# Full-array products for the turned logits and the flag sums of an attention-and-experts kernel

## The chip, the cores and the metric

One core of a Trainium2 chip runs the whole program. The metric is the device time of that core in microseconds. The engines are named as in the profile: PE is TensorE's matmul (PEld its weight load), DVE is VectorE, ACT is ScalarE, POOL is GpSimd, SP is SyncE.

## The reference

The input `x` has 4 batches of 256 rows with 256 columns. Two blocks follow each other, both with a residual:

```
sim = einsum(Q, K) / (sqrt(d) * H)
threshold = top_k(sim, 76)[0][:, :, -1:]
A = sigmoid(sim) * (sim >= threshold)
A = (A + A^T) * 0.5
x = x + (1 - gamma) * layernorm(x) + gamma * A

n = layernorm(x)
probs = softmax(n @ gate_w)
score, idx = top_k(probs, 2)            (8 experts, scores normalised)
combine = sum(score * onehot(idx)) * alpha
h = gelu(n @ fc1_w[e] + fc1_b[e])
y = h @ fc2_w[e] + fc2_b[e]
x = x + sum over e of combine[e] * y
```

## The kernel before

The rows of a batch lie on two tiles of 128 partitions, and the 256 hidden columns in two chunks. The first stage computes the similarities of all four batches and the attention of batch 0. Then comes a loop over 32 steps (4 batches of 8 experts): `up(s)` is twelve products (L470) from the normalised rows to the hidden layer of one expert, `down(s)` is twelve (L492) back, two steps later. Each number is split in a high and a low part in fp32r, which is why there are twelve. The order of each engine is written out by hand, and engines wait for each other by semaphores. The attention of batch b + 1 is worked on while the experts of batch b run.

Between the twelves PE has small steps. These matter here:

- `gate` (L423), at expert 0: four products with a stationary block of 16 columns (high and low part of the gate's weights for 8 experts). They leave the logits turned, 16 rows by 256, in the PSUM bank `p_g`. ACT copies them into `logits_t` (L651).
- `turn_logits` (L431), at expert 1 of batch 0 and expert 2 of the others: two transposes of 16 rows by 128 columns, back into `p_g`. They wait for ACT's copy. DVE then finds the two best experts (`top2`) and the combination weights `comb` (`combine`, L1077).
- `sum_missed` (L371): DVE guesses the threshold of the attention's top 76, and flags (L907, L909) the rows whose count lies outside the window that is searched. A product of the flags with a column of ones, into `p_a`, tells whether any row missed; if so, DVE searches everything again. It stands in the first stage for batch 0 and at expert 2 of batches 0 to 2 for the next one. There it follows the turn (in batches 1 and 2) or a twelve (in batch 0).
- `transpose_masked` (L401), four transposes of 128 by 128 at expert 5; `transpose_xn` (L413), four at expert 7; `bias_sums` (L444), two products at expert 7.

`warm` is a bf16 block of ones of 128 by 256, which DVE sets first of all and which `keep_warm` (L376) multiplies by itself where PE would stand. DVE sums an expert's result with its weight in `add_expert` (L1119); the down products of step s wait for the sum of step s - 2. In `p_g` the turned logits, their transposes, and two scratch areas of `combine` (`PICKED`, `WEIGHT`) lie side by side.

```
LOGITS_T = p_g[0:2 * EXPERTS, 0:N]
LOGIT_PARTS = p_g[:, N:N + TILES * 2 * EXPERTS].rearrange(...)
nc.tensor.matmul(p_a[0:1, 0:2 * TILES], ones[:], missed[:], start=True, stop=True)
last = nc.tensor.transpose(LOGIT_PARTS[:, t].rearrange("p j e -> p (j e)"),
                           logits_t[:, t * P:(t + 1) * P],
                           ident_sb[0:2 * EXPERTS, 0:2 * EXPERTS])
```

Of the kernel before, what the change touches and what calls it, by code (L numbers as in the profile page):

```python
# [13 lines left out]
P = 128  # L14
ALU = mybir.AluOpType
ACT = mybir.ActivationFunctionType
# [5 lines left out]
BF16 = mybir.dt.bfloat16  # L22
# [37 lines left out]
def xattn_moe_program(nc, x, attn, small, w, b2, out):  # L60
# [5 lines left out]
    EXPERTS = w.shape[1]  # L66
    N = HID
    BATCHES = TOKENS // N
    TILES = N // P
# [13 lines left out]
    with ExitStack() as ctx:  # L83
        def sb(name, shape, dt=F32):
            return ctx.enter_context(nc.sbuf_tensor(name, shape, dt))

        def bank(name):
            return ctx.enter_context(nc.psum_tensor(name, [P, 512], F32))

        def sem(name):  # L90
            return ctx.enter_context(nc.semaphore(name))
# [7 lines left out]
        at = 0  # L99
        for name, width in small_columns(EXPERTS, CH):  # L100
            cut[name] = small_sb[:, at:at + width]
            at += width
        gamma_sb, alpha_sb, ident_sb, iota_sb, above_sb, split_sb = (
            cut[n] for n in ("gamma", "alpha", "identity", "expert", "above", "split"))
# [29 lines left out]
        guess = sb("guess", [P, TILES])  # L134
        above = sb("above", [P, TILES, N])
        count = sb("count", [P, TILES])
        missed = sb("missed", [P, 2 * TILES])
        ones = sb("ones", [P, 1])
        any_missed = sb("any_missed", [1, BATCHES])
        left = sb("left", [P, TILES, N])  # L140
        top = sb("top", [P, TILES, WINDOW])
# [17 lines left out]
        warm = sb("warm", [P, N], BF16)  # L159
# [3 lines left out]
        xt_lo = sb("xt_lo", [P, 2, CH, N], F32R)  # L163

        logits = sb("logits", [P, TILES, EXPERTS])
        logits_t = sb("logits_t", [2 * EXPERTS, N])
        best = sb("best", [P, TILES, 8])
        best_at = sb("best_at", [P, TILES, 8], U32)
        best_f = sb("best_f", [P, TILES, 2])
# [19 lines left out]
        p_a = bank("p_a")  # L189
# [6 lines left out]
        p_g = bank("p_g")  # L196
# [38 lines left out]
        missed_sum = sem("missed_sum")  # L235
# [23 lines left out]
        xt_lo_ready = sem("xt_lo_ready")  # L259
        gate_hi_ready = sem("gate_hi_ready")  # L260
        gate_lo_ready = sem("gate_lo_ready")
        logits_t_ready = sem("logits_t_ready")
        logits_t_copied = sem("logits_t_copied")
        logits_ready = sem("logits_ready")
# [3 lines left out]
        comb_ready = sem("comb_ready")  # L268
# [10 lines left out]
        const_set = sem("const_set")  # L279
# [13 lines left out]
        block = ctx.enter_context(nc.Block())  # L293

        LOGITS_T = p_g[0:2 * EXPERTS, 0:N]
        LOGIT_PARTS = p_g[:, N:N + TILES * 2 * EXPERTS].rearrange("p (t j e) -> p t j e", t=TILES, j=2)
        at = N + TILES * 2 * EXPERTS
        PICKED = p_g[:, at:at + TILES * 2 * EXPERTS].rearrange("p (t j e) -> p t j e", t=TILES, j=2)
        at += TILES * 2 * EXPERTS
        WEIGHT = p_g[:, at:at + TILES * EXPERTS].rearrange("p (t e) -> p t e", t=TILES)  # L300
# [44 lines left out]
        def _(pe):  # L345
# [17 lines left out]
            def sum_missed(b):  # L363

                pe.wait_ge(missed_ready, b + 1)
                if b == 0:
                    pe.wait_ge(u_copied, TILES)
                    pe.wait_ge(const_set, 2)
                else:
                    pe.wait_ge(xt_lo_ready, b * CH)  # L370
                nc.tensor.matmul(p_a[0:1, 0:2 * TILES], ones[:], missed[:], start=True, stop=True).then_inc(missed_sum, 1)  # L371

            def keep_warm(products):

# [43 lines left out]
            def gate(b):  # L418

                if b == 0:  # L420
                    pe.wait_ge(gate_lo_ready, 1)
                for n, (v, k) in enumerate((v, k) for v in (xt_hi, xt_lo) for k in range(CH)):
                    last = nc.tensor.matmul(LOGITS_T, gate_parts[:, k].rearrange("p j e -> p (j e)"),  # L423
                                            v[:, b % 2, k, :], start=n == 0, stop=n == 2 * CH - 1)
                last.then_inc(logits_t_ready, 1)

            def turn_logits(b):

                pe.wait_ge(logits_t_copied, b + 1)
                for t in range(TILES):  # L430
                    last = nc.tensor.transpose(LOGIT_PARTS[:, t].rearrange("p j e -> p (j e)"),  # L431
                                               logits_t[:, t * P:(t + 1) * P],
                                               ident_sb[0:2 * EXPERTS, 0:2 * EXPERTS])
                last.then_inc(logits_ready, 1)

            def bias_sums(b):
# [66 lines left out]
            for s in range(STEPS + LAG):  # L503
                b, e = divmod(s, EXPERTS)
# [19 lines left out]
        def _(act):  # L524
# [39 lines left out]
            def sigmoid(b):  # L564

                nc.scalar.activation(half[:, b], sim[:, b], ACT.Tanh, scale=0.5).then_inc(sig_th, 1)
                act.wait_ge(sig_th, b + 1)
                if b == 0:
                    act.wait_ge(gam_ready, 1)
                nc.scalar.activation(half[:, b], half[:, b], ACT.Identity, scale=gam[:, 1:2],  # L570
                                     bias=gam[:, 1:2]).then_inc(sig_ready, 1)

            def weight_neg(e):
                if e in POOL_HI:
                    act.wait_ge(w_hi_early, POOL_HI.index(e) + 1)
                else:
                    act.wait_ge(w_hi_in[CAST_IN.index(e)], 16)
                nc.scalar.activation(w_lo[:, e], w_hi[:, e], ACT.Copy, scale=-1.0).then_inc(w_neg_ready, 1)  # L578

            def xt_hi_of(b):  # L580
                if b >= 2:
                    act.wait_ge(h_ready, (b - 1) * EXPERTS)
                for k in range(CH):
                    act.wait_ge(xn_t, b * CH + k + 1)
                    nc.scalar.activation(xt_hi[:, b % 2, k], XT_BANKS[k][:, 0:N], ACT.Copy).then_inc(xt_hi_ready, 1)

            def gelu(s):
                b, e = divmod(s, EXPERTS)
                act.wait_ge(h_ready, s + 1)
                if s >= 2:  # L590
                    act.wait_ge(h_lo_ready, s - 1)
                for c in range(CH):
                    last = nc.scalar.activation(h_act[:, s % 2, c], tiled(p_h[s % 2])[:, c, :], ACT.Gelu,  # L593
                                                bias=b1_sb[:, e, c:c + 1])
                last.then_inc(h_act_ready, 1)

            def hidden_hi(s):
                act.wait_ge(h_act_ready, s + 1)
                if s > LAG:
                    act.wait_ge(y_ready, s - LAG)  # L600
                nc.scalar.activation(h_hi[:, s % (LAG + 1)], h_act[:, s % 2], ACT.Copy).then_inc(h_hi_ready, 1)  # L601

            def base(b):

                act.wait_ge(ln1_mul, b + 1)
                for t in range(TILES):
                    last = nc.scalar.activation(x_sb[:, b, t], x_sb[:, b, t], ACT.Identity,
                                                scale=mul1[:, b, t:t + 1], bias=add1[:, b, t:t + 1])
                last.then_inc(base_ready, 1)
# [33 lines left out]
            for s in range(STEPS):  # L643
                b, e = divmod(s, EXPERTS)
                more = b + 1 < BATCHES
                if e == 7 and more:
                    xt_hi_of(b + 1)
                gelu(s)
                if e == 0:
                    act.wait_ge(logits_t_ready, b + 1)  # L650
                    nc.scalar.activation(logits_t[:], LOGITS_T, ACT.Copy).then_inc(logits_t_copied, 1)  # L651
                hidden_hi(s)
                if e == (2 if b else 1):

                    act.wait_ge(gap_ready, b + 1)
                    nc.scalar.activation(gap_th[:], gap[:], ACT.Tanh, scale=0.5).then_inc(gap_th_ready, 1)
                if s < 2:
                    weight_neg(6 + s)
                if s == 3:
                    act.wait_ge(b2_in, 16)  # L660
                    nc.scalar.activation(b2_hi[:], b2_sb[:], ACT.Copy).then_inc(b2_hi_ready, 1)
                if e == 2 and more:
                    sigmoid(b + 1)
                if e == 3 and more:
                    base(b + 1)
                if e == 5:
                    comb_parts_of(b)
                if e == 4 and b + 2 < BATCHES:
                    spread_of(b + 2)
                if e == 6 and b + 2 < BATCHES:  # L670
                    signs_of(b + 2)
                if e == 7 and b + 2 < BATCHES:
                    signs_again_of(b + 2)

        @block.gpsimd
        def _(pool):
# [64 lines left out]
                                        ALU.mult).then_inc(comb_own_ready, 1)  # L741

            nc.gpsimd.memset(neg_half[:], -0.5).then_inc(const_set, 1)
            nc.gpsimd.memset(ones[:], 1.0).then_inc(const_set, 1)
            pool.wait_ge(const_set, 2)
            nc.gpsimd.memset(comb_rows[:], 0.0).then_inc(rows_cleared, 1)
            nc.gpsimd.memset(b2_parts[:].bitcast(F32), 0.0).then_inc(rows_cleared, 1)
            pool.wait_ge(x_in[0], 16)
            weight_cast_in(3)
            rstd(veps1, rstd1, 0, ln1_veps, ln1_rstd)  # L750
# [22 lines left out]
            for s in range(STEPS):  # L773
                b, e = divmod(s, EXPERTS)
# [17 lines left out]
        def _(dve):  # L792
# [248 lines left out]
            def top2(b):  # L1041

                dve.wait_ge(logits_ready, b + 1)
                step(nc.vector.tensor_reduce(logits[:], LOGIT_PARTS.rearrange("p t j e -> p t e j"), AX.X, ALU.add))
                settle()
# [226 lines left out]
```

## Time and profile before

| | us |
|---|---|
| median of 3 runs (lowest, highest) | 126.23 (126.17, 127.64) |
| the profiled execution's own time | 126.11 |
| its span in the trace | 124.3 |
| PE busy | 116.6 |
| DVE busy | 95.4 |
| ACT busy | 83.5 |
| POOL busy | 73.5 |

The span runs from the first instruction to the last; the 1.8 us between it and the time lie around the program. Times in rows are microseconds from the span's start. The chain of waits is followed back from the last instruction: a piece stands there with the time by which it moved the end, so the pieces of an engine that never waits are its pace, not the length of its instructions. "x12" is the count of instructions in a piece.

### The profile page before, as it was taken

How to read it: one execution, taken by the hardware profiler on the slowest of the kernel's cores; microseconds unless marked ns; L12 is line 12 of the kernel's file. 1: busy time of each engine (PE TensorE's matmuls, PEld its weight loads, DVE VectorE, ACT ScalarE, POOL GpSimd, SP SyncE). 2: the span in 40 equal slices, each digit the busy share in tenths (PEclk: the TensorE clock that was granted, in tenths of full speed). 3: DMA queues.
4: the chain of work that ended last, by engine and by line, in shares of the span. 5: the costliest groups of instructions: out<-in, count | busy, mean ns of one | idle time of the engine just before them, and what ended most of it. 6: DMA issues, size and time to landing. Idle time of an engine off the chain costs nothing.

```text
span 124.3 us, 2784 instructions
## 1 busy us (share of the span) xinstructions
PE 116.6 (94%) x894; PEld 108.1 (87%) x894; DVE 95.4 (77%) x412; ACT 83.5 (67%) x208; POOL 73.5 (59%) x91
## 2 busy tenths in 40 slices
PE   6987995899999999999999999999999999999990
PEld 3633663799999999999999999999999999999990
DVE  0088898989999989999997899999857239622581
ACT  4288798799996795498857955985546454556500
POOL 2089998759899725646694356476843444844400
PEclk9999999999999999999999999999999999999999
DMA  1999969999993000020000000200000002000002
GB/s 55 198 343 405 374 146 217 224 285 160 191 203 74 4 0 0 3 90 3 0 0 0 5 0 3 84 3 5 0 0 0 5 3 81 3 0 5 0 0 84
DMA packets 3488, 10.12 MB, mean 81 GB/s; under 512 B 432, under 2 KB 976, under 8 KB 3472
## 3 DMA queue, kind: packets, MB, share of 16 engines
q0 software_dynamic: 1584, 5.77, 20.5%
q1 hardware_dynamic: 1888, 4.16, 10.3%
q8 instruction: 7, 0.11, 0.4%
q14 instruction: 9, 0.07, 0.2%
HBM read 8.81 MB, written 1.05 MB: 79 GB/s over the span
## 4 chain that ended last, share of the span: by engine, by line
PE 82%; DVE 9%; POOL 3%; issue 2%; ACT 1%; DVEq 0%
PE p_h L470 37%; PE p_y L492 35%; PE p_y L376 2%; DVE acc L1119 2%; PE p_g L423 2%; DVE top L938 1%; PE p_a L401 1%; POOL w_lo L695 1%; PE p_s L360 1%; PE p_x L413 1%; POOL rstd L680 1%; PE p_s L444 1%; PE p_g L431 1%; ACT act_waste L561 1%; DVE above L898 1%
## 5 line engine op out<-in xcount | busy, mean ns | idle before, releaser
L716 POOL TENSOR_TENSOR h_lo<-h_act,h_hi 128x512 fp32r<-128x512 f32 x31 | 40.2, 1299 | 30.4 <-ACT h_hi L601 26.8
L593 ACT ACTIVATE h_act<-p_h,small_sb 128x256 f32<-128x256 f32 x64 | 26.7, 469 | 23.6 <-PE p_h L470 23.4
L470 PE MATMUL p_h<-xt_hi,w_hi 128*128 128x256 f32 x128 | 33.0, 281 | 0.1
L1119 DVE SCALAR_TENSOR_TENSOR acc<-p_y,comb,acc 128x256 f32<-128x256 f32 x55 | 23.9, 475 | 11.9 <-PE p_y L492 11.5
L470 PE MATMUL p_h<-xt_hi,w_lo 128*128 128x256 f32 x128 | 32.8, 279 | 0.0
L492 PE MATMUL p_y<-w_hi,h_hi 128*128 128x256 f32 x126 | 25.7, 285 | 0.0
L470 PE MATMUL p_h<-xt_lo,w_hi 128*128 128x256 f32 x128 | 25.3, 280 | 0.0
L492 PE MATMUL p_y<-w_lo,h_hi 128*128 128x256 f32 x126 | 25.0, 279 | 0.0
L492 PE MATMUL p_y<-w_hi,h_lo 128*128 128x256 f32 x126 | 25.0, 280 | 0.0
L470 PEld LDWEIGHTS p_h<-xt_hi,w_hi 128*128 128x128 f32 x128 | 24.0, 188 | 0.4 <-issue 0.4
L470 PEld LDWEIGHTS p_h<-xt_hi,w_lo 128*128 128x128 f32 x128 | 24.1, 188 | 0.0
L601 ACT ACTIVATE h_hi<-h_act 128x512 fp32r<-128x512 f32 x32 | 20.2, 631 | 0.9
L492 PEld LDWEIGHTS p_y<-w_hi,h_hi 128*128 128x128 f32 x126 | 19.2, 188 | 0.2
L470 PEld LDWEIGHTS p_h<-xt_lo,w_hi 128*128 128x128 f32 x128 | 19.4, 188 | 0.0
L492 PEld LDWEIGHTS p_y<-w_lo,h_hi 128*128 128x128 f32 x126 | 19.2, 188 | 0.0
L492 PEld LDWEIGHTS p_y<-w_hi,h_lo 128*128 128x128 f32 x126 | 19.2, 188 | 0.0
L680 POOL TENSOR_TENSOR rstd<-veps,neg_half 128x2 f32<-128x2 f32 x8 | 6.6, 830 | 0.2 <-DVE veps L807 0.2
L795 DVE BATCH_NORM_STATS2 stats<-x_sb 128x6 f32<-128x256 f32 x8 | 3.0, 415 | 4.8 <-DMA x_sb<-x 4.8
L578 ACT ACTIVATE w_lo<-w_hi 128x1024 fp32r<-128x1024 f32 x6 | 6.2, 1049 | 0.6 <-POOL w_hi L684 0.6
L687 POOL DMA_DIRECT2D w_hi<-w x5 | 3.7, 736 | 4.9 <-DMA x_sb<-x 4.9
L938 DVE MAX8 top<-left 128x8 f32<-128x256 f32 x16 | 5.9, 408 | 0.4 <-DVE left L943 0.4
L376 PE MATMUL p_y<-warm 128*128 128x256 bf16 x26 | 4.9, 357 | 1.2 <-DVE warm L1131 1.2
(148 smaller groups left out, 191.4 us busy)
## 6 DMA issues: line engine op xcount, KB each, us to landing
w_lo<-w POOLq DMA_DIRECT2D x6, 512.0 KB, 5.9
w_hi<-w POOLq DMA_DIRECT2D x5, 512.0 KB, 7.8
w_sb<-w SPq DMA_DIRECT2D x3, 512.0 KB, 6.4
x_sb<-x SPq DMA_DIRECT2D x1, 768.0 KB, 9.5
out<-acc SPq DMA_DIRECT2D x3, 256.0 KB, 2.5
x_sb<-x SPq DMA_DIRECT2D x1, 256.0 KB, 4.6
out<-acc SPq DMA_DIRECT2D x2, 128.0 KB, 2.0
attn_sb<-attn SPq DMA_DIRECT2D x1, 192.0 KB, 5.2
```

The lines of the kernel that those rows point to most:

```text
L376: nc.tensor.matmul(p_y[1][:, 0:N], warm[:, 0:P], warm[:], start=True, stop=True)
L470: last = nc.tensor.matmul(tiled(p_h[s % 2])[:, c, :], w_[:, e, 0, k, c * P:(c + 1) * P], v[:, b % 2, k, :], start=n == 0, stop=n == len(pr ...
L492: last = nc.tensor.matmul(dst, v[:, s % (LAG + 1), k, t * P:(t + 1) * P], w_[:, e, 1, k, :], start=n == 0, stop=n == len(trio) - 1)
L578: nc.scalar.activation(w_lo[:, e], w_hi[:, e], ACT.Copy, scale=-1.0).then_inc(w_neg_ready, 1)
L593: last = nc.scalar.activation(h_act[:, s % 2, c], tiled(p_h[s % 2])[:, c, :], ACT.Gelu, bias=b1_sb[:, e, c:c + 1])
L601: nc.scalar.activation(h_hi[:, s % (LAG + 1)], h_act[:, s % 2], ACT.Copy).then_inc(h_hi_ready, 1)
L680: nc.gpsimd.tensor_tensor(rs[:, b, :], veps[:, b, :], neg_half[:], ALU.pow).then_inc(ready, 1)
L687: nc.gpsimd.dma_start(w_hi[:, e], w[:, e].bitcast(F32R)).then_inc(w_hi_in[CAST_IN.index(e)], 16)
L716: nc.gpsimd.tensor_tensor(h_lo[:, s % (LAG + 1)], h_act[:, s % 2], h_hi[:, s % (LAG + 1)], ALU.subtract).then_inc(h_lo_ready, 1)
L795: nc.vector.bn_stats(stats[:, t, :], x_sb[:, b, t]).then_inc(ln1_stats, 1)
L938: step_of_tile(nc.vector.max(top[:, t, 8 * r:8 * r + 8], left[:, t]))
L1119: last = nc.vector.scalar_tensor_tensor(acc[:, b % 2, t], tiled(y_bank(s, t))[:, t, :], comb[:, b, t, e:e + 1], so_far, ALU.mult, ALU.add)
```

## The change

The turn of the logits uses the full array: `logits_t` has 128 partitions, of which the rows from 16 on are set to zero once by POOL, and each transpose has 128 rows and the whole identity, and writes 128 columns of `p_g`. The results lie where the turned logits were, so `PICKED` and `WEIGHT` move up, and the gate of a later batch waits until the combination weights of the batch before are made. The flags are bf16, and the column of ones is replaced by the first 128 columns of `warm`, so that the sum is left on all 128 partitions; DVE reads the first as before. A small spacer keeps the layout of SBUF.

```diff
-        missed = sb("missed", [P, 2 * TILES])
-        ones = sb("ones", [P, 1])
+        missed = sb("missed", [P, 2 * TILES], BF16)
+        sb("spacer", [P, 8])
...
-        logits_t = sb("logits_t", [2 * EXPERTS, N])
+        logits_t = sb("logits_t", [P, N])
...
-        LOGIT_PARTS = p_g[:, N:N + TILES * 2 * EXPERTS].rearrange("p (t j e) -> p t j e", t=TILES, j=2)
-        at = N + TILES * 2 * EXPERTS
+        LOGIT_PARTS = p_g[:, 0:N].rearrange("p (t n) -> p t n", t=TILES)[:, :, 0:2 * EXPERTS].rearrange(
+            "p t (j e) -> p t j e", j=2)
+        at = N
...
-                    pe.wait_ge(const_set, 2)
...
-                nc.tensor.matmul(p_a[0:1, 0:2 * TILES], ones[:], missed[:], start=True, stop=True).then_inc(missed_sum, 1)
+                nc.tensor.matmul(p_a[:, 0:2 * TILES], warm[:, 0:P], missed[:], start=True, stop=True).then_inc(missed_sum, 1)
...
+                else:
+                    pe.wait_ge(comb_ready, b)
...
-                    last = nc.tensor.transpose(LOGIT_PARTS[:, t].rearrange("p j e -> p (j e)"),
-                                               logits_t[:, t * P:(t + 1) * P],
-                                               ident_sb[0:2 * EXPERTS, 0:2 * EXPERTS])
+                    last = nc.tensor.transpose(p_g[:, t * P:(t + 1) * P], logits_t[:, t * P:(t + 1) * P], ident_sb)
...
-                    nc.scalar.activation(logits_t[:], LOGITS_T, ACT.Copy).then_inc(logits_t_copied, 1)
+                    act.wait_ge(logits_cleared, 1)
+                    nc.scalar.activation(logits_t[0:2 * EXPERTS], LOGITS_T, ACT.Copy).then_inc(logits_t_copied, 1)
...
-            nc.gpsimd.memset(ones[:], 1.0).then_inc(const_set, 1)
-            pool.wait_ge(const_set, 2)
+            pool.wait_ge(const_set, 1)
...
+            nc.gpsimd.memset(logits_t[:], 0.0).then_inc(logits_cleared, 1)
```

No instruction changes its place on PE, but three steps change their form or their waits. This is PE at expert 2 of batch 1, before: the end of the up products, the turn (L431), the sum of flags (L371) and the first down products.

```order
L470 MATMUL p_h<-xt_hi,w_lo 128x256
L470 MATMUL p_h<-xt_lo,w_hi 128x256 x2
L431 MATMUL p_g<-small_sb,logits_t 128x16 [waits logits_t_copied]
L431 MATMUL p_g<-small_sb,logits_t 128x16
L371 MATMUL p_a<-missed,ones 1x4 [waits xt_lo_ready,missed_ready]
L492 MATMUL p_y<-w_hi,h_hi 128x256 [waits y_added,h_hi_ready]
```

The same place with the change, where the lines are L434 and L372:

```order
L471 MATMUL p_h<-xt_hi,w_lo 128x256
L471 MATMUL p_h<-xt_lo,w_hi 128x256 x2
L434 MATMUL p_g<-small_sb,logits_t 128x128 [waits logits_t_copied]
L434 MATMUL p_g<-small_sb,logits_t 128x128
L372 MATMUL p_a<-missed,warm 128x4 [waits xt_lo_ready,missed_ready]
L493 MATMUL p_y<-w_hi,h_hi 128x256 [waits y_added,h_hi_ready]
```

The instructions stand in the same order with the same waits; the outputs are wider. The gate of batch 1 on PE, before:

```order
L470 MATMUL p_h<-xt_lo,w_hi 128x256 x2
L423 MATMUL p_g<-xt_hi,gate_parts 16x256 x2
L423 MATMUL p_g<-xt_lo,gate_parts 16x256 x2
L492 MATMUL p_y<-w_hi,h_hi 128x256 [waits y_added,h_hi_ready]
L492 MATMUL p_y<-w_hi,h_hi 128x256
```

And with the change:

```order
L471 MATMUL p_h<-xt_lo,w_hi 128x256 x2
L426 MATMUL p_g<-xt_hi,gate_parts 16x256 [waits comb_ready]
L426 MATMUL p_g<-xt_hi,gate_parts 16x256
L426 MATMUL p_g<-xt_lo,gate_parts 16x256 x2
L493 MATMUL p_y<-w_hi,h_hi 128x256 [waits y_added,h_hi_ready]
```

The first product of the gate now waits for the combination weights of the batch before.

## Rows read from the trace of the kernel before

**Rows 1.** The page: busy tenths of 40 slices, granted clock, chain by engine.
```profile
DVE  0088898989999989999997899999857239622581
...
PEclk9999999999999999999999999999999999999999
...
PE 82%; DVE 9%; POOL 3%; issue 2%; ACT 1%; DVEq 0%
```

**Rows 2.** The chain in order of time, batch 0: start us, us, what.
```profile
25.21 1.41 PE p_h L470 x12
26.62 0.22 PE p_g L431 x2
26.84 1.60 PE p_h L470 x12
28.45 0.12 PE p_a L371 x2
28.57 1.61 PE p_y L492 x12
```

**Rows 3.** The chain in order of time, batches 1 and 3.
```profile
52.90 0.22 PE p_g L431 x2
...
53.24 1.56 PE p_y L492 x12
...
102.18 0.22 PE p_g L431 x2
102.40 1.61 PE p_y L492 x12
```

**Rows 4.** The chain in order of time, other small steps and the twelves behind them.
```profile
22.64 0.33 PE p_y L376 x3
...
37.22 0.44 PE p_a L401 x4
37.66 1.42 PE p_y L492 x12
...
43.74 0.24 PE p_s L444 x2
...
46.79 0.47 PE p_g L423 x4
47.26 1.41 PE p_y L492 x12
```

**Rows 5.** Timeline of PE, 52.45 to 53.6: start, us, line, tile shape, size.
```profile
52.50 0.40 PE L470 MATMUL p_h<-xt_lo,w_hi 128*128 128x256 f32 x2
52.83 0.29 PE L431 MATMUL p_g<-small_sb,logits_t 16*128 16x16 f32 x2
...
53.17 0.50 PE L492 MATMUL p_y<-w_hi,h_hi 128*128 128x256 f32 x2
53.51 0.28 PE L492 MATMUL p_y<-w_lo,h_hi 128*128 128x256 f32 x1
```

**Rows 6.** Groups of instructions: form and count, busy and mean ns, idle.
```profile
L401 PE MATMUL p_a<-small_sb,half 128*128 128x128 f32 x16 | 2.9, 312 | 0.0
...
L371 PE MATMUL p_a<-missed,ones 128*1 128x4 f32 x8 | 0.8, 167 | 0.0
```

**Rows 7.** Timeline of DVE, batch 0: the combination weights.
```profile
30.65 0.17 DVE L1077 TENSOR_TENSOR comb<-p_g,small_sb 128x16 f32<-128x16 f32 x1
```

**Rows 8.** Groups of instructions: a POOL memset of 128x256.
```profile
L747 POOL MEMSET b_parts<- 128x256 f32 x1 | 0.3, 314 | 0.0
```

**Rows 9.** The waits: who for whom, us in total, times, longest.
```profile
DVE acc L1119 <- PE p_y L492: 11.5, 9, 2.2
POOL w_hi L687 <- DMA x_sb<-x: 4.9, 1, 4.9
```

**Rows 10.** Timeline of all engines, 57.4 to 59.0: DVE's first sum of batch 1.
```profile
57.48 0.85 DVE L1119 SCALAR_TENSOR_TENSOR acc<-p_y,comb,x 128x256 f32<-128x256 f32 x2
...
58.89 0.28 PE L492 MATMUL p_y<-w_hi,h_hi 128*128 128x256 f32 x1
```

More of the change, by code:

```diff
@@ L261, in xattn_moe_program @@
         gate_lo_ready = sem("gate_lo_ready")
+        logits_cleared = sem("logits_cleared")
         logits_t_ready = sem("logits_t_ready")
```

## The prediction

> **What bounds the kernel now.** I read the chain of waits first, because a small change in TensorE's products is worth something only if TensorE sets the end. The chain by engine gives PE 82% of the span, and the line of granted clocks reads 9 in every slice, full speed (2.4 GHz), so no figure below has to be corrected for the clock [rows 1]. The reader is to see in the chain in order of time that from about 23 us to 118 us there are only PE pieces, one behind the other: a twelve of up products (L470), a twelve of down products (L492), and between them the small steps. A plain twelve takes 1.41 us (up) or 1.42 us (down) [rows 2, 4]. Whatever is taken from PE there comes off the end, unless another engine becomes late.
>
> The small steps are what the change touches, and their price has two halves. Two turns of the logits stand in the chain as 0.22 us, the sum of missed flags as 0.12 us. But the twelve behind each is longer than a plain one: 1.60 behind the turn of batch 0, 1.61 behind its sum, 1.56 behind the pair of batch 1, 1.61 behind the turn of batch 3 [rows 2, 3]. The timeline of PE in batch 1 shows where this lies. Pairs of products start 0.23 to 0.24 us apart in a plain stretch; here the pair at 52.50 should be followed at 52.74 and the turn starts at 52.83, and the pair at 53.17 should be followed at 53.40 and the next starts at 53.51 [rows 5]. So about 0.1 us is lost going into the small steps and 0.1 coming out, once for both when they stand together.
>
> Other small steps lose nothing. Four full-array transposes of the mask take 0.44, and the twelve behind them 1.42. The bias sums take 0.24 and the gate, whose stationary block has only 16 columns, 0.47, with a plain twelve behind it [rows 4]. The tile shapes differ: 16*128 for the turn [rows 5], 128*1 for the sum, 128*128 for the mask's transposes [rows 6]. That is what I take the toll to hang on.
>
> The Trainium skill, page TensorEngine Tiling (Array Packing), section Key Properties, says that changing the tiling mode drains the engine. The turn with its 16 rows agrees, by the 0.19 us of its twelve [rows 2]. The gate with 16 columns would by that rule pay too, and it does not [rows 4]; there the measurement decides. This weakens the rule as a reason for the flags' sum, and the second half of my forecast rests on rows alone.
>
> **The change part by part.** Toll and products now, against a plain twelve: batch 0, turn 0.22 + (1.60 - 1.41) = 0.41; batch 0, sum 0.12 + (1.61 - 1.42) = 0.31; batch 1, both, (53.24 - 52.90) + (1.56 - 1.42) = 0.48; batch 2 repeats it, 0.48; batch 3, turn alone, 0.22 + (1.61 - 1.42) = 0.41. The sum is 2.09 us [rows 2 to 4].
>
> Turn, new: the same instruction as the mask's transposes, 128*128 with 128 columns moving, 0.44 / 4 = 0.11 each without a toll [rows 4, 6]. Two per batch are 0.22, four batches 0.88. The bounds: 0 if it hid wholly behind the weight loads, 0.41 per batch if the toll stays. I take 0.22, since the row is of the very form.
>
> By the Trainium skill, page TensorE: Matmul & The Clock Gate, section Back-to-back issue gap, a product with 128 moving columns has a gap of 134 cycles against 60 up to 64 columns. That speaks against widening the turn, and by it eight turns would cost about 8 x 74 / 2.4 = 247 ns more (an estimate from that page). The trace has 0.11 us for one turn at either width, so I charge nothing [rows 2, 4].
>
> Sum of flags, new: a 128x128 bf16 block of ones, four columns moving, one instruction where the 32-bit form took two per sum (eight for four sums [rows 6]). No row has it. Nearest below: one of the old pair, 0.06. Nearest above: the warm-up products with the same block and 256 columns, 0.33 / 3 = 0.11 [rows 4]. I take 0.11, because the load of 128 columns is the same. Whether bf16 among 32-bit products has a toll of its own cannot be read: the warm-up products stand before a wait. Bounds of the whole step: 0 (wholly hidden) and 0.31 (as now). Three sums on the chain are 0.33. The fourth, in the first stage, lies where DVE carries the chain, and I price it at nothing.
>
> New total: 0.88 + 0.33 = 1.21. Gain 2.09 - 1.21 = 0.88.
>
> The new wait of the gate in batches 1 to 3, for the combination weights of the batch before, is met some 16 us earlier: the gate of batch 1 stands at 46.79, and DVE writes the weights of batch 0 at 30.65 [rows 4, 7]. Queued behind it are a twelve of down products. The new clearing of the logits' buffer is a POOL memset of the form that takes 0.31 us now, in place of one of a single column [rows 8]; POOL stands 4.9 us waiting for the input right behind it [rows 9], and the first turn, which reads that buffer, is at 26.62 [rows 2]. If that cover were gone, 0.31 us. ACT's added wait is met by then; the flags in bf16 are the same number of DVE instructions. All at nothing.
>
> What is late next? At the down products of the third expert, PE needs DVE's sum of the batch's first expert, which ends at 57.48 + 0.85 = 58.33; the first product that waits for it starts at 58.89 [rows 10]. That is 0.56 us of slack, a little less for its weight load. DVE waits for PE 11.5 us in 9 places [rows 9], so it is paced by PE and moves forward with it; within one batch PE runs ahead by some 0.15 us only.
>
> Sum: the profiled execution took 126.11 us (span 124.3), less 0.88 is 125.23; it stands 0.12 below the median of the runs, 126.23. The detailed timeline of batch 1 gives the pair a little more, 1.01 - 0.47 = 0.54 in place of 0.48 [rows 5]. I forecast 125.2 us.
>
> **The rivals.** First, the block of ones keeps the toll: bf16 among 32-bit products costs what the column did. Then a sum costs 0.31 wherever it stands, and where it stands with the turn the toll is merely moved: 0.22 + 0.31 is no better than 0.48. Left are the turns of batches 0 and 3, 2 x 0.19 = 0.38: 125.7. For it: the gate shows that the number of columns is not what costs, so the kind of number may be. Against: the product is of full shape and half the instructions.
>
> Second, and slower: the toll is not the shape but the wait. Turn and sum are both released by a semaphore of another engine, and the gate of batches 1 to 3, which is free, waits for nothing. Then the toll stays, and the gate gets one three times: 126.11 + 3 x 0.19 = 126.7. It decides if a wait that is met long before still costs PE the pull of the next load. Against it: the mask's transposes and the bias sums wait too, and pay nothing [rows 4].
>
> Third, the gain is given back to DVE. DVE carries its own work from batch to batch, and once PE is 0.56 us ahead it stands at that sum. Then no more than that comes through: 126.11 - 0.56 = 125.6. For: DVE's slices before that place are 9s [rows 1]. Against: its waits for PE [rows 9].
>
> **How the numbers follow.** The forecast has 0.67, the toll that stays with the ones 0.15, the gain given back 0.09, the costing wait 0.06, and 0.03 is left for what I do not see. The lowest time of the bounds is a sum that hides wholly, 126.11 - (2.09 - 0.88) = 124.9; the highest is 126.7. With some tenths for another chip and day (the runs of before span 126.17 to 127.64) I give 124.6 to 126.4, which leaves out the costing wait. Two per cent, about what a measurement of this kernel can tell from no change, are 2.5 us; more than everything the touched steps cost now. Hence faster 0.02, same 0.96, slower 0.02.
>
> **What would show it right or wrong.** Right: in the chain, the twelves behind turn and sum go back to 1.41 or 1.42, the two transposes stay at 0.22, the sum is 0.11 or less with half the instructions, and the span is near 123.4. The first rival shows as 1.6 behind the sum of batch 0 and a plain twelve behind the turn; the second as 1.6 behind the gate; the third as an idle PE before the down products of the third expert. A span that falls by over 2 us, or a chain that leaves PE between 23 and 118 us, would make the prediction wrong.

## The result and the profile after

The changed kernel takes 125.18 us in the median of 6 runs (124.88 to 125.55), the kernel before 126.20 in 6 runs (125.95 to 127.64). The ratio is 0.9928 with a 95% interval of 0.9903 to 0.9954: a little faster, within two per cent. The median lies 0.02 us from the forecast of 125.2; how much of that is luck is said below.

The profiled execution has a span of 123.8 us against 124.3. The chain of waits of the kernel after, in order of time, shows the steps that were priced; start, us, what. Its lines answer to those of before in [rows 2] and [rows 3], and the last to the gate in [rows 4].

```profile
23.54 1.64 PE p_h L471 x12
...
25.65 1.40 PE p_h L471 x12
27.05 0.22 PE p_g L434 x2
27.27 1.40 PE p_h L471 x12
28.67 0.02 PE p_a L372
28.69 1.52 PE p_y L493 x12
...
46.82 0.47 PE p_g L426 x4
47.29 1.41 PE p_y L493 x12
...
52.94 0.22 PE p_g L434 x2
53.16 0.01 PE p_a L372
53.16 1.52 PE p_y L493 x12
...
77.45 0.22 PE p_g L434 x2
77.66 0.01 PE p_a L372
77.67 1.47 PE p_y L493 x12
...
101.88 0.22 PE p_g L434 x2
102.10 1.37 PE p_y L493 x12
...
116.40 1.43 PE p_y L493 x12
```

The two wide transposes are still 0.22, and the twelve behind them in batch 0 is a plain one, 1.40 where it was 1.60. The sum of flags has split in two: 0.01 to 0.02 of its own and about 0.1 in the twelve behind it (1.52; in batch 2 only 0.05, 1.47). Together that is 0.02 + (1.52 - 1.42) = 0.12 in batch 0, where it was 0.31. Behind the gate with its new wait stands a plain twelve.

The groups of the kernel after show the forms: tile shape, size, count, busy and mean ns, idle. The flags' sum is four instructions where it was eight [rows 6], and the turn has the mask's shape.

```profile
L434 PE MATMUL p_g<-small_sb,logits_t 128*128 128x128 f32 x8 | 1.5, 272 | 0.0
...
L372 PE MATMUL p_a<-missed,warm 128*128 128x4 bf16 x4 | 0.7, 174 | 0.0
...
L749 POOL MEMSET logits_t<- 128x256 f32 x1 | 0.3, 311 | 0.0
```

The timeline of PE in batch 1 answers to [rows 5].

```profile
52.54 0.40 PE L471 MATMUL p_h<-xt_lo,w_hi 128*128 128x256 f32 x2
52.78 0.38 PE L434 MATMUL p_g<-small_sb,logits_t 128*128 128x128 f32 x2
53.00 0.17 PE L372 MATMUL p_a<-missed,warm 128*128 128x4 bf16 x1
53.02 0.48 PE L493 MATMUL p_y<-w_hi,h_hi 128*128 128x256 f32 x2
53.34 0.40 PE L493 MATMUL p_y<-w_lo,h_hi 128*128 128x256 f32 x2
```

The turn now starts 0.24 behind the pair before it, the pace of a plain stretch (it was 0.33). From that pair to the second pair of down products it is 0.80 us, where it was 1.01.

The span of the profiled execution fell by 0.5 and the median time by 1.0. To compare like with like I take what I call PE's stretch below: from the start of the first up twelve to the end of the last down twelve in the chain. After, it is 116.40 + 1.43 - 23.54 = 94.29 us. Before, the same two pieces stood at 23.09 and 116.95 (1.43 long): 95.29. So the stretch gained 1.00, and the profiled execution after had lost 0.45 ahead of it, in the first stage. It is the slowest of its six, whose spans lie between 123.1 and 123.8. In the profiles of the experiments, whose first stage is almost the same code, the first twelve starts anywhere from 22.90 to 23.37 us (and once at 23.66, with the slow start told at the end), so I take this difference for the scatter of single executions. The medians, on which it weighs less, agree with the stretch. Place by place, from the start of the turn to the end of the next twelve of down products, the chain after is shorter by 0.39 in batch 0 and by 0.17, 0.22 and 0.25 in the others, together 1.03: all the rest of the stretch, taken together, moved by 0.03.

### The profile page after: what moved, and what is told of

The parts are those of the page before. It is cut to its first block, busy times and chain, and to the rows that moved or that the text cites. A ratio compares the mean times of both kernels' runs of the same rounds, so it can differ in the third digit from the quotient of the medians.

```text
span 123.8 us, 2780 instructions
## 1 busy us (share of the span) xinstructions
PE 116.0 (94%) x890; PEld 108.1 (87%) x890; DVE 95.5 (77%) x412; ACT 83.7 (68%) x208; POOL 73.8 (60%) x91
## 4 chain that ended last, share of the span: by engine, by line
PE 77%; DVE 10%; DMA 4%; POOL 3%; issue 2%; ACT 1%; SPq 0%; DVEq 0%
PE p_h L471 37%; PE p_y L493 34%; DMA x_sb<-x 4%; DVE acc L1121 2%; PE p_g L426 2%; DVE top L940 1%; PE p_a L402 1%; POOL w_lo L697 1%; PE p_x L414 1%; POOL rstd L682 1%; ACT act_waste L562 1%; PE p_s L445 1%; DVE above L900 1%; PE p_a L414 1%; PE p_g L434 1%
## 5 line engine op out<-in xcount | busy, mean ns | idle before, releaser
L1121 DVE SCALAR_TENSOR_TENSOR acc<-p_y,comb,acc 128x256 f32<-128x256 f32 x55 | 23.9, 475 | 11.7 <-PE p_y L493 11.1
```

The source lines that it names most:

```text
L1121: last = nc.vector.scalar_tensor_tensor(acc[:, b % 2, t], tiled(y_bank(s, t))[:, t, :], comb[:, b, t, e:e + 1], so_far, ALU.mult, ALU.add)
```

## The experiments

**One half of the change at a time.** The first leaves the flags as they were (it has the clearing of `logits_t` and the gate's wait, which the wide turn needs), the second leaves the turn, and the third has nothing but the gate's new wait. The second line of the fence is as before and only shows what is left.

```diff
# the turn only
+                    last = nc.tensor.transpose(p_g[:, t * P:(t + 1) * P], logits_t[:, t * P:(t + 1) * P], ident_sb)
                 nc.tensor.matmul(p_a[0:1, 0:2 * TILES], ones[:], missed[:], start=True, stop=True).then_inc(missed_sum, 1)
# the flags only
+                nc.tensor.matmul(p_a[:, 0:2 * TILES], warm[:, 0:P], missed[:], start=True, stop=True).then_inc(missed_sum, 1)
# the wait only
+                else:
+                    pe.wait_ge(comb_ready, b)
```

> The full-array turn alone; the flags' sum stays a 32-bit column of ones. Theory (a toll of about 0.19 us for each place at which PE leaves the full-array shape): the turns of batches 0 and 3 lose their toll, 2 x 0.19 = 0.38 us; in batches 1 and 2 the sum behind the turn still leaves the shape, so nothing is gained there. Time 0.4 us below before, about 125.8; behind the turn of batch 0 a twelve of 1.41, behind the sum of batch 0 still 1.6. Rival (each small step has a toll of its own): four turns gain, 0.7 to 0.8 us. Rival (the price is in the wait): no gain, and three gates with a new wait cost 0.6 us.

> The flags' sum in bf16 with the full block of ones alone; the turn stays at 16 rows. Theory (toll per place): batch 0's sum goes from 0.31 to about 0.13, in batches 1 and 2 the turn keeps the toll of the place. Gain 0.2 to 0.3 us, which a comparison can hardly tell from none; in the chain the sum of batch 0 shows it. Rival (each step its own toll): three sums gain, 0.5 to 0.6 us.

> The kernel before, with the gate's new wait alone. Theory: a wait that is met some 16 us before costs nothing, time as before within 0.2 us, twelves behind the gate of 1.41. Rival (the wait is what costs): three gates at 0.19 us, 0.6 us slower, and twelves of 1.6 behind them.

| | median us | ratio to before, 95% interval | PE's stretch, us |
|---|---|---|---|
| before (its time beside them, its stretch from the profile above) | 126.09 | | 95.29 |
| turn only | 125.78 | 0.9974 (0.9959 to 0.9989) | 94.96 |
| flags only | 125.89 | 0.9979 (0.9949 to 1.001) | 95.10 |
| gate's wait only | 126.09 | 1.0009 (0.9986 to 1.0033) | 95.30 |

The two halves gain 0.33 and 0.19 us of the stretch, together 0.52, while both at once gain 1.00. So the toll belongs to the place and not to the step: where turn and sum stand side by side, widening one of them leaves it. The chain of the kernel with the turn only, in batches 0 and 1:

```profile
26.62 0.22 PE p_g L435 x2
26.84 1.40 PE p_h L472 x12
28.25 0.12 PE p_a L373 x2
28.37 1.61 PE p_y L494 x12
...
52.71 0.22 PE p_g L435 x2
52.92 0.12 PE p_a L373 x2
53.05 1.61 PE p_y L494 x12
```

The twelve behind the turn of batch 0 is plain; the one behind the old sum still has its 0.2, and in batch 1 the pair costs 0.22 + 0.12 + (1.61 - 1.42) = 0.53, as the first rival reckoned it, rather more than the 0.48 of before. For the flags alone the interval reaches just over 1, so the time does not tell it from no change; its chain does, by the same place of batch 0:

```profile
28.61 0.02 PE p_a L370
28.64 1.52 PE p_y L491 x12
...
52.91 0.22 PE p_g L430 x2
53.14 0.11 PE p_a L370
53.25 1.52 PE p_y L491 x12
```

In batch 1 the pair still costs 0.22 + 0.11 + (1.52 - 1.42) = 0.43, 0.05 less than before; with both filled up it is 0.33.

The wait alone changes neither the time nor the stretch, and the twelve behind the gate of batch 1 stays plain:

```profile
47.07 0.47 PE p_g L425 x4
47.54 1.41 PE p_y L494 x12
```

The second rival falls: a wait that is met long before costs PE nothing here.

**Each form by itself, twelve times.** The differences are small, so I put one form at a time where nothing else small stands: first in the down products of experts 1, 2 and 4 of every batch, 12 places, written into the bank that the down products then overwrite. The operands are constants. The computation is otherwise that of the kernel before; what the added product gives is thrown away.

```diff
                 for t in range(TILES):
...
+                if e in (1, 2, 4):
+                    p_e = p_y[s % 2]
+                    nc.tensor.matmul(p_e[0:1, 0:4], ones[:], ident_sb[:, 0:4], start=True, stop=True)
```

The other forms have this line in its place, the turns for i = 0 and 1; `...` stands for start and stop:

```
two turns of 16 rows      nc.tensor.transpose(p_e[:, 16 * i:16 * i + 16], ident_sb[0:16, :], ident_sb[0:16, 0:16])
two turns of 64 rows      nc.tensor.transpose(p_e[:, 64 * i:64 * i + 64], ident_sb[0:64, :], ident_sb[0:64, 0:64])
two turns of 128 rows     nc.tensor.transpose(p_e[:, i * P:(i + 1) * P], ident_sb, ident_sb)
one column, bf16          nc.tensor.matmul(p_e[0:1, 0:4], warm[:, 0:1], warm[:, 0:4], ...)
full block, 32 bits       nc.tensor.matmul(p_e[:, 0:4], ident_sb, ident_sb[:, 0:4], ...)
full block, bf16          nc.tensor.matmul(p_e[:, 0:4], warm[:, 0:P], warm[:, 0:4], ...)
16 columns, 32 bits       nc.tensor.matmul(p_e[0:16, 0:4], ident_sb[:, 0:16], ident_sb[:, 0:4], ...)
16 columns, fp32r         nc.tensor.matmul(p_e[0:16, 0:4], gate_parts[:, 0].rearrange("p j e -> p (j e)"), gate_parts[:, 0, 0, 0:4], ...)
```

> The kernel before, with two more transposes of 16 rows (constant operands, nothing late to wait for, result overwritten) ahead of the down products of experts 1, 2 and 4 of each batch: 12 places. Theory (shape toll): 12 x (0.22 + 0.19) = 4.9 us slower. Rival (the wait is the price): 12 x 0.22 = 2.6 us.

> The same 12 places with a 32-bit product of one stationary column and four moving columns, as the flags' sum of before. Theory (toll, from shape or from the kind of number): 12 x 0.31 = 3.7 us slower. Rival (the wait is the price): 12 x 0.12 = 1.4 us.

> The same 12 places with one bf16 column and four moving columns. If the single column is what costs: 12 x (0.03 + 0.19) = 2.6 us slower or more. If the 32-bit numbers are what costs: as the full bf16 block, 12 x 0.13 = 1.6 us or less.

> The same 12 places with a 32-bit product of a full 128x128 block and four moving columns. If the single column is what costs: no toll, only two instructions with full loads, 12 x 0.22 = 2.6 us at most. If the 32-bit numbers are what costs: the toll on top, 12 x (0.22 + 0.19) = 4.9 us.

> The same 12 places with the changed kernel's form, a full bf16 block of ones and four moving columns. Theory (no toll for the full shape, and the chain after gives 0.12 to 0.13 us for one): 12 x 0.13 = 1.5 us slower. Rival (bf16 among 32-bit products has a toll): 12 x 0.3 = 3.6 us.

> The same 12 places with two full-array transposes, the changed kernel's form of the turn. Theory: 12 x 0.22 = 2.6 us slower, 2.4 us less than the two transposes of 16 rows cost (5.06). Rival (the toll hangs on the place and not on the shape): 4.9 us.

> The same 12 places with a 32-bit product of 16 stationary columns, as many as the gate has, and four moving ones. If every shape of fewer columns pays: as one column, 3.9 us slower. If 16 columns are as free as the gate's: 12 x 0.12 = 1.4 us or less.

> The same 12 places with two transposes of 64 rows. If any shape of fewer rows than 128 pays: 5 us slower, as with 16 rows. If the toll grows with what is left empty: between 2.6 and 5 us.

> The same 12 places with one fp32r product of 16 stationary columns, the gate's own block, and four moving columns where the gate has 256. It asks why the gate pays no toll. If the kind of number is why: one load without a toll, 12 x 0.06 to 0.13 us, 0.7 to 1.6 us slower. If the long moving operand is why: the toll is there, 12 x (0.06 + 0.19) = 3.0 us or more.

Time is the difference of the medians (two runs each) to the three runs of before beside them, stretch the difference of PE's stretch to 95.29, and the last column is the stretch by 12. The two measures differ by up to 0.3 us, but for the last line, so the last column is good to some 0.02 us.

| added in 12 places | time, us | stretch, us | one place, us |
|---|---|---|---|
| two turns, 16 rows | +5.06 | +4.80 | 0.40 |
| two turns, 64 rows | +5.30 | +5.48 | 0.46 |
| two turns, 128 rows | +2.55 | +2.73 | 0.23 |
| one column, 32 bits | +3.88 | +3.75 | 0.31 |
| one column, bf16 | +3.50 | +3.45 | 0.29 |
| 16 columns, 32 bits | +3.72 | +3.84 | 0.32 |
| full block, 32 bits | +2.96 | +2.67 | 0.22 |
| full block, bf16 | +1.65 | +1.60 | 0.13 |
| 16 columns, fp32r | +2.23 (interval takes in no change) | +1.46 | 0.12 |

The groups of the added products show the forms, one row from each of six kernels. With 16 rows:

```profile
L485 PEld LDWEIGHTS p_y<-small_sb 16*128 16x128 f32 x24 | 2.3, 135 | 1.6
```

With one column in bf16:

```profile
L484 PEld LDWEIGHTS p_y<-warm 128*1 128x1 bf16 x12 | 0.9, 79 | 1.6
```

With 16 columns of 32 bits:

```profile
L484 PEld LDWEIGHTS p_y<-small_sb 128*16 128x16 f32 x24 | 1.3, 95 | 1.6
```

With the full 32-bit block:

```profile
L484 PEld LDWEIGHTS p_y<-small_sb 128*128 128x128 f32 x24 | 3.7, 188 | 0.0
```

With the full bf16 block:

```profile
L484 PEld LDWEIGHTS p_y<-warm 128*128 128x128 bf16 x12 | 1.1, 95 | 0.5
```

With 16 columns of fp32r, the gate's own block:

```profile
L484 PEld LDWEIGHTS p_y<-gate_parts 128*16 128x16 f32 x12 | 1.1, 94 | 0.0
```

The last figure of a row is the idle time of the weight loader ahead of these loads. It is 1.6 us for 12 places, 0.13 each, in the three that pay the toll (and in the other two, 64 rows and one 32-bit column), 0.0 for the full 32-bit block, the turns of 128 rows and the fp32r columns, and 0.5, or 0.04 each, for the full bf16 block. So ahead of a product that pays the toll the weight loader stands: that is the 0.1 on the way in that the prediction read from the timeline [rows 5].

The chain shows the way out. With two turns of 16 rows, batch 0:

```profile
31.79 0.22 PE p_y L485 x2
32.01 1.56 PE p_y L496 x12
```

With two turns of 128 rows, batch 0:

```profile
31.40 0.22 PE p_y L485 x2
31.62 1.41 PE p_y L496 x12
```

With one bf16 column, batch 0:

```profile
31.57 0.10 PE p_y L484
31.66 1.61 PE p_y L495 x12
```

With the full 32-bit block, batch 0:

```profile
31.77 0.12 PE p_y L484 x2
31.89 1.47 PE p_y L495 x12
```

With 16 columns of 32 bits, batch 0:

```profile
31.43 0.14 PE p_y L484 x2
31.56 1.56 PE p_y L495 x12
```

What follows. Fewer rows pay, be it 16 or 64: the two turns cost 0.17 to 0.23 us more than with 128 rows. Fewer columns pay in 32 bits and in bf16: one bf16 column costs 0.29 and the whole bf16 block, with 128 times the weights, 0.13. The change of the flags' sum is worth 0.31 - 0.13 = 0.18, and it needs both of its halves: bf16 with one column gains 0.02, which is no more than the measures differ by; the full block in 32 bits gains 0.09; the full block in bf16 the rest. The full 32-bit block is two products with two full loads and costs 0.22 (a little over the 0.22 for 12 places, 2.6 us, that was expected at most), which is two times the 0.11 of a mask's transpose and leaves nothing for a toll; in bf16 it is one product, 0.13. So the shape is what pays the toll (all the smaller ones tried but 16 columns of fp32r), and bf16 is what makes the full shape cheap. And no added product here waits for anything late, yet those of a smaller shape pay.

The run with fp32r columns has a wide interval (ratio 0.998 to 1.0316), for a reason told below. Its stretch was therefore taken from the gate of batch 0 on, 26.06 to 121.17 or 95.11 us, where before has 24.73 to 118.38 or 93.65.

## Why the prediction was right, and where it was off, point by point

**That TensorE sets the end, and what is taken from it comes off.** Right. The chain after is PE throughout from 23.5 to 117.8 us; stretch and median gained 1.00 and 1.02. No slack ran out, and the third rival falls: what DVE waits for PE over the span is almost as long as before [rows 9], 11.1 us against 11.5:

```profile
L1121 DVE SCALAR_TENSOR_TENSOR acc<-p_y,comb,acc 128x256 f32<-128x256 f32 x55 | 23.9, 475 | 11.7 <-PE p_y L493 11.1
```

**The turn at 0.22 without toll.** Right in batch 0, to the hundredth. The longer gap for 128 moving columns that the Trainium skill states (page TensorE: Matmul & The Clock Gate, section Back-to-back issue gap), by which the prediction's estimate had eight turns cost 0.25 us more, did not appear: 0.22 for two stood in the chain at either width, by the lines after and [rows 2].

**The sum at 0.11, with 0 to 0.31 as bounds.** 0.12 in batch 0 of the kernel after, 0.13 in the twelve added places. Its sign, a twelve of 1.41 or 1.42 behind a sum of 0.11 or less, is not what the chain shows: the sum is 0.01 to 0.02 there, and 0.1 of its price lies in the twelve of 1.52. The first rival, that bf16 among 32-bit products keeps the toll, falls with the same runs.

**The sum of the terms.** Forecast 0.88, measured 1.00 in the stretch and 1.02 in the medians; here a size was off. That 125.2 came out to 0.02 us is luck in part: the forecast was counted from one execution of 126.11, 0.09 below the median of 126.20, and that made up for most of the gain that it had too small. The lower bound did not follow from the terms either: it let only the sums hide, while the turn's own bound of 0 would have given 126.11 - 2.09 = 124.0. The total that remains was put at 1.21 us. By the chain after it is 0.22 (turn, batch 0), 0.12 (sum, batch 0), 0.22 + 0.01 + (1.52 - 1.42) = 0.33, 0.22 + 0.01 + (1.47 - 1.42) = 0.28, and 0.22 + (1.37 - 1.42) = 0.17, together 1.12. The first three are as forecast or within 0.01; the terms of batches 2 and 3 are 0.05 each too large, as the twelve behind was shorter than was reckoned, 1.47 us in batch 2 and in batch 3, at 1.37, shorter than a plain one. The same showed before: the twelve behind the pair of batch 1 was 1.56 and not 1.61. The prediction saw in the timeline that the pair was worth 0.54 and not 0.48 and kept the smaller number. The same step of 0.05 stands behind the added turns of 16 rows, 1.56 in some places and 1.61 in others. Why, no run here tells.

**What the toll hangs on.** The step named the shape, and that holds. But one argument beside it was wrong. I took the gate as showing that the number of columns is not what costs, and so thought less of the Trainium skill's rule that a change of tiling mode drains the engine (page TensorEngine Tiling (Array Packing), section Key Properties). The twelve added products with 16 columns of 32 bits cost 0.32 each, as much as one column. What sets the gate apart is that its numbers are fp32r: the same 16 columns with a short moving operand cost 0.12, so it is not the gate's long moving operand that hides a toll. Read as the prediction reads it, with each tile shape a mode of its own, the rule asks a toll for every one of these shapes. A toll was measured for 16 and 64 rows, for 1 column in 32 bits and bf16, and for 16 columns in 32 bits, and not for 16 columns in fp32r; that the toll is a drain no trace here shows by itself. Whether one column of fp32r or 16 of bf16 would pay was not tried.

**The new wait and the clearing at nothing.** Right for the wait, by its own run and by the plain twelve behind the gate. The clearing took 0.31 us on POOL, beside the wait for the input; that it cost nothing was argued, and had no run of its own. It fits the median, and the kernel with the turn only, which has the clearing too, starts its first twelve at 23.10 where before has 23.09.

## What to carry to other kernels

Between dense full-array products in which PE sets the end, look at the piece behind a small product as well as at the product: here 0.2 us of toll stood there, as much as the two small transposes themselves. Filling a small product up to 128 rows and 128 columns, with zeros or with more ones, removed it. For a 32-bit column the filling alone gave half of what was to be had (0.09 of 0.18 us), since full loads of 32 bits cost something themselves; bf16 gave the other half. The toll belongs to the place, so of two small products side by side both must be filled up: one alone changed the pair by 0.05 us either way. And the fp32r product of 16 columns paid no toll, so there was nothing to fill up.

## What the runs showed that I had not expected

The kind of number decides whether 16 stationary columns pay: 0.32 us in plain 32 bits, 0.12 in fp32r; the gate's four fp32r products take 0.47 with a plain twelve behind them.

A load of a 128x128 block took 188 ns in 32 bits and 95 ns in bf16 in the rows above, about half. The Trainium skill has the fast weight load, on for 128 weights that are not FP32, as about twice as fast where it was measured (page TensorE: Matmul & The Clock Gate, section Weight-path perf modes — Fast Weight Load (FWL) and DoubleRow). The two rows fit that but do not show it, as 16 columns of 32 bits took 95 ns too, and other rows with full blocks lie between: 139 ns for the added turns of 128 rows, 130 ns for the bf16 block of the warm-up products in the run with the full bf16 block.

Some executions begin the loop slowly. In the profiled one with the fp32r columns the three warm-up products ahead of it took 0.64 and the first up twelve 2.41 us:

```profile
23.02 0.64 PE p_y L376 x3
23.66 2.41 PE p_h L470 x12
26.06 0.46 PE p_g L423 x4
```

In the kernel after the same three took 0.33 and the twelve 1.64. The granted clock reads 1.00, full speed, in both, so the trace does not say why; most products of this twelve start 0.21 to 0.22 us apart, and those behind the gate 0.11 to 0.12. This costs such an execution about 1 us: 0.31 + 0.77 by these pieces, and 0.91 between the two runs of that kernel, 128.88 and 127.97 us. It is as large as the whole gain of this change: with so small a difference, medians of several runs or a stretch of the chain must be compared, and not two spans.
